# Four-layer graph network on eight cores: the spread products of the message layers contract over 32 partitions instead of 128

## The chip, the cores and the metric

The kernel runs as one program on the 8 cores of one Trainium2 chip. Each core takes 16 of the 128 graphs and shares nothing with the others. The metric is the device time of the slowest core in microseconds (us), from the start to the end of one execution.

## The reference, cut to what matters

There are 128 graphs of 64 nodes with 128 features each. Four layers follow one another, each with a residual and a layer norm. The change touches layer 0, whose inner function has two message steps, and the message half of layer 2, which in this kernel is computed with the same code:

```python
for l in range(2):                                   # layer 0: two message steps
    ai = einsum('bnd,od->bno', h, wi); aj = einsum('bnd,od->bno', h, wj)
    m = relu(ai[:, :, None, :] + aj[:, None, :, :] + b1[l])     # 64 x 64 pairs of nodes
    m = (einsum('bijd,od->bijo', m, w2[l]) + b2[l]) * adj[..., None]
    h = h + m.sum(axis=2)
# layer 1: attention scores relu(p_i + q_j) . a2 over all pairs, softmax, weighted sum
# layer 2: relu(p_i + q_j) @ W2, layer norm of each pair, sum over j weighted by adj
# layer 3: normalised adjacency, matmul, relu
```

Since the second matmul is linear, the kernel sums the rectified pairs with the weights of `adj` first and multiplies the sum by `w2` once. What costs time is the table of all pairs (i, j) of each graph: 64 x 64 x 128 values.

## The kernel before, in words

**Units.** A unit `s` is two graphs (`b` = 0, 1), 128 nodes on 128 partitions. Units 0 to 7 are the first message step, 8 to 15 the second, 16 to 23 the message half of layer 2 (`NEAR_L0` = 16, `NEAR` = 24). So the same unit of work runs 24 times on each core, and between unit 15 and unit 16 lie the attention layer and the layer norm over pairs of layer 2.

**One unit.** The partition of the pair table holds the neighbour j of one graph of a parity, the free axis holds (i, feature). The row a_i of a node has to be present on all partitions, and this is done with TensorE:
- `near_project` (L316, L280) computes a and c; ScalarE copies them out; `near_split` (POOL, L508 to L514) cuts a into three bf16 parts, high, mid and low, whose sum is a.
- `near_flatten` (L608) sends the parts through six small DMAs on SP's queue into `spread`: partition `32 q + 3 par + part` holds one part of the rows of parity `par` in quarter `q` of the nodes. Only 6 of each 32 partitions hold data, the others are zero.
- `near_spread` (L342) is the spread product: for a step `k` (0 to 3) and a graph `b` two bf16 matmuls (`h` = 0, 1), each over all 128 partitions with 512 columns, fill the two banks of the PSUM tile `wide[b]`. The stationary operand `sel[:, 2b + h, :]` is zero outside quarter `2b + h`, so that product picks one quarter and adds its three parts.
- `near_form` (DVE, L485) takes the maximum of that tile and of -c, 1024 columns, and writes half of a slot of `pairs`. There are 8 such forms in a unit, in the order (k, b).
- `near_weigh` (L355) multiplies the full slot by windows of the adjacency: four f32 products into the four 32-row strips of `sums_b`, each in two passes, so 8 matmul records.
- `near_copy_r` (ScalarE, L443) copies `sums_b` out after the fourth weighing of a unit; `near_select` (POOL) takes the own blocks; `near_gather` (L370, L372), `near_output` (L377) and `near_join` end the unit; `near_turn` (L303) transposes the new x for the second message step.

**The order on TensorE** is written by hand in `near_pe`. Step k of unit s is: spread (k, b=0); a weighing (k-2 of this unit, or k+2 of the last one when k < 2); spread (k, b=1); then one piece of other work: k=0 the output of unit s-2, k=1 a transpose, k=2 the projection of unit s+2, k=3 the gather of unit s-1.

**The waits that bind it.** Spread number n waits until form n-2 has emptied its half of `wide` (`near["maxed"] >= n - 1`). A weighing waits for both forms of its slot. The first weighing of a unit also waits for ScalarE's copy of `sums_b` of the unit before (`near["r_out"]`). The first three steps of unit 16 use `side` in place of `wide`, and their spreads stand between the products of the last tiles of layer 2 (L934).

**The constant.** `sel_d` comes from the host as f32, is loaded on ScalarE's queue at the start (`sel_f`) and is cast to bf16 by DVE (L1183), ahead of the first spread.

Of the kernel before, what the change touches and what calls it, by code (L numbers as in the profile page):

```python
# [21 lines left out]
BF16 = mybir.dt.bfloat16  # L22
# [3 lines left out]
P = 128  # L26
NB, N, D = 128, 64, 128
# [4 lines left out]
CH = 512  # L32
TILES = 4 * GU
TILE = 32 * N
RG = 32
PARTS = 3
# [85 lines left out]
def after(eng, semaphore, count):  # L122

    if count > 0:
        eng.wait_ge(semaphore, count)


def program(nc, out, x_nodes, x_feats, adj_cross, adj_diag, adj_nodes_d, adj_rows_d,
# [3 lines left out]
    def sb(name, shape, dt=F32):  # L132
        return ctx.enter_context(nc.sbuf_tensor(name, shape, dt))

    def sem(name):
        return ctx.enter_context(nc.semaphore(name))

    def sems(prefix, names):
        return {nm: sem(f"{prefix}_{nm}") for nm in names.split()}

    with ctx:
# [22 lines left out]
        ident = sb("ident", [P, P])  # L164
        ones = sb("ones", [P, 1])
        block_of = sb("block_of", [P, 4])
        sel_f = sb("sel_f", [P, 4, P])
        sel = sb("sel", [P, 4, P], BF16)
        w2_mean = sb("w2_mean", [P, 2])
        window_a2 = sb("window_a2", [P, 63])  # L170
        window_neg = sb("window_neg", [P, 2, 64])
# [10 lines left out]
        spread = sb("spread", [P, 2, 4 * CH], BF16)  # L182
# [51 lines left out]
        loaded = sems("loaded", "blocks_first block_of w0 w1 b1 rows cols ident sel x_nodes x_first x_feats blocks diag nodes adj_rows")  # L234
# [6 lines left out]
        sel_ready = sem("sel_ready")  # L241
# [8 lines left out]
        def flat_count(s):  # L250

            return FLAT * (s // 2 + 1) - (32 if s % 2 == 0 else 0)
# [66 lines left out]
        def near_in_side(s, k):  # L319

            return s == NEAR_L0 and k < 3

        def near_bank(s, k, b):
            return side if near_in_side(s, k) else wide[b]

        def near_spread(pe, s, k, b):

            n = 8 * s + 2 * k + b
            if k == 0 and b == 0:
                pe.wait_ge(flat[s % 2], flat_count(s))  # L330
                if s == 0:
                    pe.wait_ge(flat_low, 32)
            if near_in_side(s, k):
                pe.wait_ge(near["maxed"], n)
                pe.wait_ge(l2["lin_out"], 3 * NG)
                pe.wait_ge(l2["std_out"], 1)
            else:
                after(pe, near["maxed"], n - 1)
            if (s, k) == (NEAR_L0, 3):
                pe.wait_ge(l2["squared"], 2 * NG * TILES - 1 + b)  # L340
            for h in range(2):
                m = nc.tensor.matmul(near_bank(s, k, b)[:, h * CH:(h + 1) * CH], sel[:, 2 * b + h, :],  # L342
                                     spread[:, s % 2, k * CH:(k + 1) * CH], start=True, stop=True)
            m.then_inc(near["spreaded"], 1)

        def near_weigh(pe, s, k):
# [33 lines left out]
        def near_pe(pe, s, k):  # L380
            first, last = (NEAR_L0, NEAR) if l2b(s) else (0, NEAR_L0)
            early = s == NEAR_L0
            if early and k == 3:
                near_spread(pe, s + 1, 0, 0)
            elif not early and (s, k) != (NEAR_L0 + 1, 0):
                near_spread(pe, s, k, 0)
            elif early and k == 2:
                near_spread(pe, s, 3, 0)
                l2_mean(pe, NG * TILES - 1)
                near_spread(pe, s, 3, 1)  # L390
            if k >= 2:
                near_weigh(pe, s, k - 2)
            elif s > first:
                near_weigh(pe, s - 1, k + 2)
            if not early:
                near_spread(pe, s, k, 1)
            if k == 0 and s - 2 >= first:
                near_output(pe, s - 2)
            if k == 1 and NU <= s + 2 < NEAR_L0:
                near_turn(pe, s + 2)  # L400
            if k == 2 and s + 2 < last:
                near_project(pe, s + 2)
            if k == 3 and s > first:
                if s == 1:
                    pe.wait_ge(loaded["ident"], 16)
                    pe.wait_ge(loaded["w1"], 16)
                near_gather(pe, s - 1)
# [303 lines left out]
        def form_slot_free(v, *form):  # L711

            at = FORM_ORDER.index(form)
            if at < 4:
                v.wait_ge(near["weighted"], 4 * (NEAR_L0 - 1) + at + 1)
            elif FORM_ORDER[at - 4][0] == "l1":
                _, g, n = FORM_ORDER[at - 4]
                v.wait_ge(l1["scored"], scored_after(g, DVE_POS[g][n]))
            else:
                _, tile = FORM_ORDER[at - 4]  # L720
                v.wait_ge(l2["y_filled"], 2 * tile + 2)
# [455 lines left out]
        def _(v):  # L1177
# [2 lines left out]
            v.wait_ge(loaded["b1"], 16)  # L1180
            near_split(v, 0)
            v.wait_ge(loaded["sel"], 16)
            nc.vector.tensor_copy(sel[:, :, :], sel_f[:, :, :]).then_inc(sel_ready, 1)  # L1183
            nc.vector.memset(w_blocks[:, :, :].rearrange("p u c -> p (u c)"), 0.0).then_inc(consts, 1)
            nc.vector.memset(window_a2[:, :], 0.0).then_inc(consts, 1)
            nc.vector.memset(window_neg[:, :, :].rearrange("p z c -> p (z c)"), 0.0).then_inc(consts, 1)
# [102 lines left out]
        def _(act):  # L1289
            act.dma_start(x0_t[:, 0:2, :], x_feats[:, 0:2, :]).then_inc(loaded["x_first"], 16)  # L1290
            act.dma_start(rows[:, R_B1[0]:R_B1[0] + 1, :], row_pack[:, 0:1].to_broadcast([P, 1, P])) \
                .then_inc(loaded["b1"], 16)
            act.dma_start(sel_f[:, :, :], sel_d).then_inc(loaded["sel"], 16)

            act.wait_ge(built, 1)
            nc.scalar.copy(std[:, 0, 0:1], ones[:, :]).then_inc(table_in, 1)
# [235 lines left out]
def constants():  # L1532

    ident = np.eye(P, dtype=np.float32)

    sel = np.zeros((P, 4, P), np.float32)
    for q in range(P // RG):
        for par in range(2):
            for part in range(PARTS):
                sel[RG * q + PARTS * par + part, q, par * N:(par + 1) * N] = 1.0  # L1540
    block_of = np.zeros((P, 4), np.float32)
    block_of[np.arange(P), np.arange(P) % 8 // 2] = 1.0
    return {"ident_d": ident, "sel_d": sel, "block_of_d": block_of}
# [51 lines left out]
```

## Time and profile before

| what | before |
|---|---|
| median of 3 runs (lowest, highest) | 508.04 us (507.26, 508.74) |
| the profiled execution: its time, the span of its slowest core | 508.06 us, 506.3 us |
| spans of the 8 cores | 500.9 to 506.3 us |
| busy share of PE, DVE, ScalarE, POOL | 92%, 81%, 45%, 39% |
| weight loads of PE | 33% |
| mean granted clock of TensorE on the slowest core | 0.981 of 2.4 GHz |

A busy PE is not a PE at its peak, because matmuls are pipelined: a record runs from the entry of the first column to the arrival of the last result, and records overlap. How long TensorE is really taken by a product is read from the distance between the starts of products that follow each other. A clock of 1.00 is 2.4 GHz.

### The profile page before, as it was taken

Reading aid. Unit: us, or ns where it says so; the run is one execution under the profiler, and the core shown is the slowest. Engines: PE = TensorE matmul, PEld = TensorE weight load, DVE = VectorE, ACT = ScalarE, POOL = GpSimd, SP = SyncE. Lnnn points to the kernel's source line nnn. Section 1 sums busy time; section 2 is a strip of 40 time slices with the busy share of each in tenths; the row PEclk is TensorE's granted clock in tenths of the full one; section 3 lists DMA queues with packets and bytes.
Section 4 is the critical chain, followed back from the end, with each engine's and each line's share of the span. In section 5 each row is a group of like instructions: output and inputs, shape, how many; then the busy total and the mean of one; then the engine's idle time right before and its main releaser. Section 6 shows DMA issues by size and latency. Waiting matters only on the chain.

```text
span 506.3 us, 7230 instructions; the slowest of 8 cores (500.9 to 506.3 us)
## 1 busy us (share of the span) xinstructions
PE 463.6 (92%) x2666; PEld 169.2 (33%) x2666; DVE 408.2 (81%) x414; ACT 227.5 (45%) x421; POOL 195.5 (39%) x301
## 2 busy tenths in 40 slices
PE   2898999999999989869899999999999998999983
PEld 1233333333333323222233433333433323333332
DVE  5699999999999899698979654778554369999986
ACT  2013322232223426667667486766766533222323
POOL 1344677444654269797102000001014015556441
PEclk9999999999999999989999999999999999999995
DMA  4720000000000000000000000000000000000001
GB/s 105 229 78 12 10 9 10 13 12 9 9 16 9 1 1 1 1 0 2 0 1 1 0 1 0 0 1 0 1 1 8 9 4 13 8 10 11 9 0 41
DMA packets 12490, 8.19 MB, mean 16 GB/s; under 512 B 10272, under 2 KB 11168, under 8 KB 12456
## 3 DMA queue, kind: packets, MB, share of 16 engines
q1 hardware_dynamic: 11672, 6.20, 4.4%
q0 software_dynamic: 352, 1.08, 0.7%
q10 hardware_dynamic: 432, 0.46, 0.4%
q8 instruction: 21, 0.34, 0.3%
q14 instruction: 13, 0.11, 0.1%
HBM read 4.85 MB, written 0.52 MB: 11 GB/s over the span
## 4 chain that ended last, share of the span: by engine, by line
PE 69%; DVE 15%; issue 7%; ACT 5%; POOL 2%; DMA 2%; ACTq 0%; POOLq 0%; DVEq 0%
PE wide L934 20%; PE wide L342 14%; PE sums_b L355 13%; DVE pairs L485 8%; PE side L953 3%; PE sums_b L953 3%; DVE pairs L731 3%; PE misc L280 2%; PE side L670 2%; PE side L759 2%; DMA rows<-in_row_pack 1%; POOL pool_tile L742 1%; PE misc L370 1%; ACT pool_tile L941 1%; ACT pairs L919 1%
## 5 line engine op out<-in xcount | busy, mean ns | idle before, releaser
L485 DVE TENSOR_TENSOR pairs<-wide,c_neg 128x1024 f32<-128x1024 f32 x186 | 219.4, 1218 | 21.7 <-PE wide L342 20.5
L342 PE MATMUL wide<-spread,sel 128*128 128x512 bf16 x372 | 114.0, 391 | 12.9 <-DVE pairs L485 7.9
L934 PE MATMUL wide<-pairs,w 128*128 128x512 f32 x256 | 121.4, 609 | 2.3 <-ACT pool_tile L941 1.9
L908 DVE TENSOR_TENSOR pairs<-p,q 128x2048 f32<-128x2048 f32 x32 | 73.2, 2291 | 40.1 <-PE wide L934 29.3
L355 PE MATMUL sums_b<-pairs,windows 128*32 128x512 f32 x768 | 102.9, 609 | 0.5 <-DVE pairs L485 0.3
L941 ACT ACTIVATE pool_tile<-wide,cols 128x1024 f32<-128x1024 f32 x64 | 71.0, 1115 | 46.1 <-PE wide L934 45.7
L934 PEld LDWEIGHTS wide<-pairs,w 128*128 128x128 f32 x256 | 45.7, 190 | 71.0 <-issue 65.7
L342 PEld LDWEIGHTS wide<-spread,sel 128*128 128x128 bf16 x372 | 25.2, 98 | 110.2 <-DVE pairs L485 77.1
L508 POOL TENSOR_TENSOR a_full<-a_sb,rows 128x128 f32<-128x128 f32 x23 | 14.4, 625 | 89.5 <-ACT a_sb L418 89.4
L731 DVE TENSOR_TENSOR pairs<-p,wide 128x2048 f32<-128x2048 f32 x19 | 42.3, 2276 | 4.1 <-ACT wide L701 4.1
L742 POOL TENSOR_TENSOR pool_tile<-p,q 128x2048 f32<-128x2048 f32 x11 | 39.6, 3621 | 7.5 <-PE sums_b L759 3.7
L443 ACT ACTIVATE r_sb<-sums_b,block_of 128x128 f32<-128x128 f32 x92 | 26.3, 369 | 32.2 <-PE sums_b L355 32.2
L418 ACT COPY a_sb<-misc 128x128 f32<-128x128 f32 x24 | 6.4, 265 | 66.6 <-PE misc L280 53.8
L976 POOL TENSOR_TENSOR weights<-inv_rows,adj_rows 128x512 f32<-128x512 f32 x2 | 2.6, 1292 | 86.1 <-DVE inv_rows L970 86.1
L919 ACT ACTIVATE pairs<-pairs 128x2048 f32<-128x2048 f32 x17 | 32.3, 1902 | 3.4 <-DVE pairs L908 3.4
L520 POOL TENSOR_TENSOR r_half<-r_sb 128x256 f32<-128x256 f32 x23 | 16.8, 732 | 37.1 <-ACT r_sb L443 37.1
L355 PEld LDWEIGHTS sums_b<-pairs,windows 128*32 128x32 f32 x768 | 15.6, 108 | 41.5 <-issue 30.9
L548 POOL TENSOR_TENSOR x<-f_sums,o_sb 128x128 f32<-128x128 f32 x22 | 10.1, 458 | 36.5 <-ACT o_sb L455 35.9
L455 ACT COPY o_sb<-misc 128x128 f32<-128x128 f32 x22 | 5.9, 266 | 38.8 <-PE misc L377 38.8
L450 ACT COPY rt_sb<-misc 128x128 f32<-128x128 f32 x24 | 6.4, 265 | 36.4 <-PE misc L372 36.3
L747 ACT ACTIVATE pool_tile<-pool_tile 128x2048 f32<-128x2048 f32 x11 | 21.0, 1908 | 3.7 <-POOL pool_tile L742 3.6
L913 DVE TENSOR_SCALAR pairs<-pairs 128x2048 f32<-128x2048 f32 x15 | 19.1, 1275 | 0.5
(188 smaller groups left out, 514.6 us busy)
## 6 DMA issues: line engine op xcount, KB each, us to landing
spread<-parts SPq DMA_DIRECT2D x142, 16.0 KB
w<-in_mats SPq DMA_DIRECT2D x1, 768.0 KB, 8.9
rows<-in_row_pack SPq DMA_DIRECT2D x1, 640.0 KB, 7.9
adj_rows<-in_adj_rows_d POOLq DMA_DIRECT2D x1, 512.0 KB, 5.9
adj_loops<-in_adj_diag POOLq DMA_DIRECT2D x1, 512.0 KB, 6.6
x<-in_x_nodes SPq DMA_DIRECT2D x1, 512.0 KB, 8.4
x_t<-in_x_feats SPq DMA_DIRECT2D x1, 384.0 KB, 8.1
adj_blocks<-in_adj_cross SPq DMA_DIRECT2D x1, 320.0 KB, 5.7
```

The lines of the kernel that those rows point to most:

```text
L342: m = nc.tensor.matmul(near_bank(s, k, b)[:, h * CH:(h + 1) * CH], sel[:, 2 * b + h, :], spread[:, s % 2, k * CH:(k + 1) * CH], start=True ...
L355: m = nc.tensor.matmul(near_sums[32 * q:32 * q + 32, :], windows[:, s % 4, q, 32 * k:32 * k + 32], pairs[:, pairs_slot(s, k), q * CH:(q + ...
L443: m = nc.scalar.activation(r_sb[:, e, :], near_sums[:, e * D:(e + 1) * D], ACT.Copy, scale=block_of[:, e:e + 1])
L485: nc.vector.tensor_tensor(pairs[:, pairs_slot(s, k), b * 2 * CH:(b + 1) * 2 * CH].rearrange("p (i d) -> p i d", d=D), near_bank(s, k, b)[: ...
L731: nc.vector.tensor_tensor(tile_out(forms[:, form_slot("l1", g, n), :]), a, c, ALU.max).then_inc(l1["formed"], 1)
L742: nc.gpsimd.tensor_tensor(tile_out(pool_tile[:, m % 2, :]), a, c, ALU.subtract).then_inc(l1["pooled"], 1)
L747: nc.scalar.activation(pool_tile[:, m % 2, :], pool_tile[:, m % 2, :], ACT.Relu).then_inc(l1["relued"], 1)
L908: nc.vector.tensor_tensor(tile_out(forms[:, form_slot("l2", tile), :]), a, c, ALU.add).then_inc(l2["formed"], 1)
L919: nc.scalar.activation(slot, slot, ACT.Relu).then_inc(l2["relued"], 1)
L934: m = nc.tensor.matmul(wide[h][:, c * CH:(c + 1) * CH], w[:, W2C, :], forms[:, form_slot("l2", tile), (2 * h + c) * CH:(2 * h + c + 1) * C ...
L941: nc.scalar.activation(squares[:, tile % 2, h, :], wide[h][:, :], ACT.Square, bias=cols[:, C_B2C:C_B2C + 1]) \
L953: m = nc.tensor.matmul(scores[g][32 * q:32 * q + 32, :], window_mean[:, 31 - t:63 - t], squares[:, tile % 2, q // 2, (q % 2) * CH:(q % 2 + ...
```

## The change

The stationary operand `sel` loses its quarter index: all four quarters hold the same 32-row pattern one below the other, [128, 128] in place of [128, 4, 128]. Each spread product takes the 32 partitions of its own quarter from `sel` and from `spread`, not 128. The two products of a tile (`h` = 0, 1) therefore lie in different row tiles of the array, 0 and 1 for `b` = 0, 2 and 3 for `b` = 1. The number of matmuls, their columns, their destinations, all waits and the order stay as they are. The load of `sel_f` shrinks from 256 KB to 64 KB, and its cast from 512 to 128 columns.

```diff
-        sel_f = sb("sel_f", [P, 4, P])
-        sel = sb("sel", [P, 4, P], BF16)
+        sel_f = sb("sel_f", [P, P])
+        sel = sb("sel", [P, P], BF16)
...
             for h in range(2):
-                m = nc.tensor.matmul(near_bank(s, k, b)[:, h * CH:(h + 1) * CH], sel[:, 2 * b + h, :],
-                                     spread[:, s % 2, k * CH:(k + 1) * CH], start=True, stop=True)
+                of_quarter = slice(RG * (2 * b + h), RG * (2 * b + h) + RG)
+                m = nc.tensor.matmul(near_bank(s, k, b)[:, h * CH:(h + 1) * CH], sel[of_quarter, :],
+                                     spread[of_quarter, s % 2, k * CH:(k + 1) * CH], start=True, stop=True)
             m.then_inc(near["spreaded"], 1)
...
-            nc.vector.tensor_copy(sel[:, :, :], sel_f[:, :, :]).then_inc(sel_ready, 1)
+            nc.vector.tensor_copy(sel[:, :], sel_f[:, :]).then_inc(sel_ready, 1)
...
-            act.dma_start(sel_f[:, :, :], sel_d).then_inc(loaded["sel"], 16)
+            act.dma_start(sel_f[:, :], sel_d).then_inc(loaded["sel"], 16)
...
-    sel = np.zeros((P, 4, P), np.float32)
+    sel = np.zeros((P, P), np.float32)
     for q in range(P // RG):
         for par in range(2):
             for part in range(PARTS):
-                sel[RG * q + PARTS * par + part, q, par * N:(par + 1) * N] = 1.0
+                sel[RG * q + PARTS * par + part, par * N:(par + 1) * N] = 1.0
```

## Rows read from the trace of the kernel before

**Rows 1.** The cores: span and mean granted clock.
```profile
core 7: 506.3 us, clock 0.981
```

**Rows 2.** The page's chain that ended last, shares of the span by line.
```profile
PE wide L934 20%; PE wide L342 14%; PE sums_b L355 13%; DVE pairs L485 8%; PE side L953 3%; PE sums_b L953 3%; DVE pairs L731 3%; PE misc L280 2%; PE side L670 2%; PE side L759 2%; DMA rows<-in_row_pack 1%; POOL pool_tile L742 1%; PE misc L370 1%; ACT pool_tile L941 1%; ACT pairs L919 1%
```

**Rows 3.** Windows: stretch, its length, busy PE, PEld, DVE, ACT, POOL, clock, DMA.
```profile
26.50:37.80 11.30, 10.63 (x72) 3.66 (x69) 10.96 (x11) 2.42 (x9) 5.13 (x15) 1.00 0.14 44
...
100.12:110.24 10.12, 9.97 (x70) 3.71 (x68) 9.41 (x9) 2.84 (x11) 4.81 (x10) 1.00 0.06 13
...
171.00:182.30 11.30, 11.30 (x68) 3.86 (x60) 9.74 (x9) 4.58 (x12) 3.10 (x6) 1.00 0.00 0
...
448.87:458.99 10.12, 9.86 (x69) 3.56 (x67) 9.53 (x10) 2.69 (x10) 5.84 (x13) 1.00 0.05 11
```

**Rows 4.** The waits: us in total, times, longest.
```profile
DVE pairs L485 <- PE wide L342: 20.5, 50, 2.9
```

**Rows 5.** PE's timeline over one unit: start, length, line, tile.
```profile
100.10 0.59 PE L342 MATMUL wide<-spread,sel 128*128 128x512 bf16 x2
100.63 1.07 PE L355 MATMUL sums_b<-pairs,windows 128*32 128x512 f32 x8
101.62 0.60 PE L342 MATMUL wide<-spread,sel 128*128 128x512 bf16 x2
102.07 0.27 PE L303 MATMUL misc<-ident,x 128*128 128x128 f32 x1
102.49 0.60 PE L342 MATMUL wide<-spread,sel 128*128 128x512 bf16 x2 [0.15 <-DVE pairs L485]
103.05 1.06 PE L355 MATMUL sums_b<-pairs,windows 128*32 128x512 f32 x8
104.05 0.60 PE L342 MATMUL wide<-spread,sel 128*128 128x512 bf16 x2
104.49 0.38 PE L316 MATMUL misc<-w,xt_near 128*128 128x128 f32 x2
...
105.39 0.61 PE L342 MATMUL wide<-spread,sel 128*128 128x512 bf16 x2
...
107.37 0.55 PE L370 MATMUL misc<-adj_blocks,c_pos 128*128 128x64 f32 x4
...
108.03 0.59 PE L342 MATMUL wide<-spread,sel 128*128 128x512 bf16 x2
...
110.00 0.39 PE L377 MATMUL misc<-w,rt_sb 128*128 128x128 f32 x2
110.22 0.59 PE L342 MATMUL wide<-spread,sel 128*128 128x512 bf16 x2
```

**Rows 6.** The same unit, weight loads (PEld).
```profile
100.62 0.16 PEld L355 LDWEIGHTS sums_b<-pairs,windows 128*32 128x32 f32 x8 [0.42 <-issue]
101.62 0.11 PEld L342 LDWEIGHTS wide<-spread,sel 128*128 128x128 bf16 x2 [0.84 <-DVE pairs L485]
```

**Rows 7.** DVE's timeline, the same unit and one of the second step.
```profile
101.22 1.21 DVE L485 TENSOR_TENSOR pairs<-wide,c_neg 128x1024 f32<-128x1024 f32 x1
103.49 1.21 DVE L485 TENSOR_TENSOR pairs<-wide,c_neg 128x1024 f32<-128x1024 f32 x1
107.57 1.22 DVE L485 TENSOR_TENSOR pairs<-wide,c_neg 128x1024 f32<-128x1024 f32 x1 [0.31 <-PE wide L342]
...
146.31 0.28 DVE L493 BATCH_NORM_STATS2 halves<-x 128x6 f32<-128x128 f32 x1
146.51 1.23 DVE L485 TENSOR_TENSOR pairs<-wide,c_neg 128x1024 f32<-128x1024 f32 x1
```

**Rows 8.** ScalarE's timeline, the same unit: the copy of `sums_b`.
```profile
101.76 1.14 ACT L443 ACTIVATE r_sb<-sums_b,block_of 128x128 f32<-128x128 f32 x4 [1.19 <-PE sums_b L355]
```

**Rows 9.** Line 342 alone: duration in ns, minimum, median, maximum.
```profile
L342 PE MATMUL wide<-spread,sel x372: 376/379/634, 13.7 to 486.9; 128*128 128x512 bf16 x186
L342 PE MATMUL side<-spread,sel x12: 379/379/390, 395.4 to 408.6; 128*128 128x512 bf16 x12
```

## The prediction, made before the changed kernel was run

> **What bounds the kernel now.** I read the cores first: core 7 sets the time with 506.3 us of span at a clock of 0.981 [rows 1]; its execution took 508.06 us, the median of the runs is 508.04 us, so what the sum takes off one comes off the other. Then the chain that ended last: line 342, the spread products, has 14% of it and the weighings (L355) 13%, against 8% for the forms on DVE [rows 2]. DVE is 81% busy over the span, but the stage decides. The windows show it: a unit takes 10.12 us in the first message step and in layer 2's message half alike, with PE busy for 9.97 and 9.86 us of it and DVE for 9.41 and 9.53 us, at clock 1.00 [rows 3]. The chain has that same 10.12 us from unit to unit for ten units running. And DVE waits for the spreads 50 times, 20.5 us in all [rows 4], while the forms could follow each other faster. So a message unit is bound by TensorE's order of work, with DVE close behind.
>
> Busy is not enough for the account, since records overlap. From the starts of one unit [rows 5]: the two products of a spread are 0.60 - 0.38 = 0.22 us apart ([rows 5, 9]), so a spread occupies 0.43 to 0.44 us (104.05 to 104.49, where other work follows it). Spread to weighing is 0.53 us (100.10 to 100.63), which is 0.10 more: a switch between full products and products of 32 columns. I call it a switch and price it at 0.11, the length of the two weight loads that stand at that point [rows 6]. Weighing to spread is 1.00 us with the switch back (103.05 to 104.05). The other work: output 0.22 (110.00 to 110.22), projection 0.90 (104.49 to 105.39), gather 0.66 (107.37 to 108.03), and the transpose, for which no successor comes at once, half an output, 0.11. A unit is thus 4 x (0.53 + 1.00 + 0.44) + 0.22 + 0.11 + 0.90 + 0.66 = 9.77 us. The rest is the one wait for DVE: the transpose is through at 102.18, the next spread starts at 102.49, 0.31 us. 9.77 + 0.31 = 10.08, against 10.12 measured; the account closes.
>
> **What the change does to it.** *The spreads.* Two products in different row tiles with different banks can run side by side. Nothing in this trace runs in row tiles. The nearest rows are the weighings, whose products lie in four column tiles: 8 records of about 0.6 us, four tiles by two passes, fit in 1.06 us [rows 5], two passes of 0.43 to 0.44 one behind the other, so within a pass all four run at once. Bounds for a spread: 0.43 us if nothing overlaps, 0.22 if all does. I take 0.22, as the weighings do it fully. 0.21 us less, eight times a unit.
>
> The Trainium skill says the same of row tiles ("TensorE: Matmul & The Clock Gate", Part 3: matmuls in distinct row groups start some 4 ns apart); by it the pair would be 0.22 us too, and no run here has shown it yet.
>
> *The switches.* The spreads now have another tile shape than the full products too. Between spread and weighing a switch stands already. New ones come between spread and the other work: in, four times a unit, and out again after output, transpose and gather (the way out of the projection is already one, from 64-column products). Seven at 0.11 = 0.77 us. Bounds: 0 if row tiles need none, and 0.27 if the array has to run empty first: the 0.379 us record less 0.22 of columns is 0.16 of fill [rows 9], plus 0.11 of load [rows 6].
>
> *TensorE's sum after:* 4 x (0.33 + 1.00 + 0.33) + (0.22 + 0.11) + (0.11 + 0.11) + 0.90 + (0.66 + 0.11) = 8.86 us, 0.91 less.
>
> *What is late next.* Two things take over. DVE: forms in a row are 1.135 us apart (101.22 to 103.49 is two of them), 8 x 1.135 = 9.08 us, plus 0.20 where a unit also takes statistics (146.31 to 146.51), 9.28 [rows 7]. And ScalarE's copy of `sums_b`: the last weighing of a unit starts at 100.63, the copy at 101.76, it takes 1.14 us to 102.90 [rows 5, 8], and only then, at about 102.95, may the next unit's first weighing begin: 2.32 us from start to start, whatever TensorE does. Its own work between them shrinks from 2.42 us with the wait for DVE to 1.00 + 0.33 + 0.22 + 0.33 = 1.88. So 0.44 us of new wait stand behind 8.86: a unit of 9.30 us, just above both sums of DVE. Behind the waiting weighing stand the spreads (k=2, b=1) and all later ones, which is why the wait counts in full. The gain is 10.12 - 9.30 = 0.82 us a unit.
>
> *The other edits.* The `sel` load is 192 KB smaller and its cast shorter; the first spread waits for the `spread` DMAs, not for the cast, so 0; if the smaller load lets the others land earlier, at most 0.5 us. The six spreads in `side` stand between the products of layer 2, which TensorE bounds: 6 x 0.21 = 1.26 less, 12 new switches 1.32 more, 0. POOL and SP have no more work than before; in a shorter unit POOL's 4.81 us [rows 3] still leave half of it.
>
> **The sum.** Units at 10.12 us: eleven in the two message steps and four in layer 2, 15 x 0.82 = 12.3. The last two units of the second step carry the attention layer's projections and TensorE is busy for all 11.30 us of the window [rows 3]: 16 spreads x 0.21 = 3.4, less 14 switches x 0.11 = 1.5, gives 1.9. The first three units, where DVE has extra work (10.96 of 11.30 us [rows 3]): 1.0. The four outer units of layer 2's message half: 1.4. Together 16.6 us, so 508.04 - 16.6 = 491.5 us.
>
> Its own range: all at DVE's floor is 7 x 1.04 + 8 x 0.84 = 14.0 for the 15 units and some 7.0 for the rest, 487; a spread of 0.27 and dearer switches give some 0.5 a unit back, 498.
>
> **Rivals.**
> 1. *Switches between the bounds.* All 15 switches of a unit at the new price x, 8.86 + 15 (x - 0.11): at 0.15 the unit is 9.46 and more with the copy's wait in it, up to 9.8; a gain of 0.3 to 0.6 us a unit, over some 20 unit-equivalents (16.6 / 0.82) 6 to 12 us: 496 to 502. For it: a 64-column product's way back to a spread looks dearer than 0.11 in the projection. Chance 0.11. At x = 0.19 the unit is 10.1 and nothing is gained: within 0.3%, chance 0.05.
> 2. *The array runs empty at every switch of rows, the one that ends on the other side.* x = 0.27: 8.86 + 15 x 0.16 = 11.26 us a unit, 1.14 more than now, by 20 is +23: 531 us. The place is each of the 15 changes around line 342; the point from which it decides is 0.19 us. Against it: the switches in [rows 5] between 128 and 32 columns cost 0.10, less than the 0.16 of fill, so there nothing ran empty. For it: no switch of rows is in the trace. The chance is 0.10. The Trainium skill ("TensorEngine Tiling (Array Packing)", Key Properties) speaks for it: a change of tiling mode drains the engine. By that, 531; the trace disagrees for column tiles and is silent for row tiles.
> 3. *No overlap.* The pair stays 0.43, with seven new switches: 9.77 + 0.77 = 10.54, the wait for DVE shrinks to 0.09, 10.63, +0.5 a unit, 518 us. Against it: the weighings [rows 5]. Chance 0.06.
> 4. *The clock.* A maximum of 634 ns for a spread product [rows 9], against 379, shows what half the clock does to it; at the start it stands so. If 32-row products with more idle time let the granted clock fall in the message units, TensorE's 8.86 us become some 15, and the time goes beyond 590 us. For it: nothing in the stage, which is at 1.00 [rows 3]. Chance 0.02.
>
> **How the numbers follow.** Likeliest case 0.66; rivals as given. Faster by over 0.3% (1.5 us, about what can be told from no change): 0.66 + 0.11 = 0.77. Within: 0.05. Slower: 0.10 + 0.06 + 0.02 = 0.18. The range leaves the slow cases above and a few in 100 below: 486 to 509. The likeliest case alone is 487 to 498.
>
> **What would show it.** In the profile after: the two products of line 342 start at nearly one time, a pair of records lasting 0.38 to 0.40 instead of 0.60 us; the distance from spread to weighing falls from 0.53 to 0.32; spread to output or transpose is 0.33, not 0.44; a unit takes 9.3 us; in it the first weighing of a unit waits for ScalarE's r_sb, and DVE's waits for line 342 fall well below 20.5 us. A spread-to-output distance of 0.44 or more with starts close together would be rival 2; starts still 0.22 apart rival 3. I would be wrong if row tiles cost more to enter than column tiles do, and low if the sum of TensorE, having more room, lets DVE run without a gap.

## The result: 0.5% faster, where 3% was forecast

| | before | changed |
|---|---|---|
| median us (21 runs each) | 507.85 | 504.97 |
| lowest us | 506.56 | 503.31 |
| ratio to before, 95% interval | | 0.9952, 0.9936 to 0.9967 |
| spans of the 8 cores, profiled execution | 500.9 to 506.3 | 491.7 to 502.6 |

The sign is right, the size is not: 2.9 us came where 16.6 were forecast, and 504.97 lies inside the range of 486 to 509 only because slower cases had been let in. The ratio leaves out the runs that were disturbed as a whole.

**The cores tell the story first.** Core by core, span and mean granted clock of the changed kernel:

```profile
...
core 2: 502.1 us, clock 0.956
...
core 4: 493.2 us, clock 0.980
...
core 6: 502.6 us, clock 0.956
core 7: 491.7 us, clock 0.980
```

Before, all eight cores had 0.975 to 0.982 (core 7: [rows 1]). Now two cores have 0.980 and spans of 492 and 493 us, four (1, 2, 5, 6) have 0.956 to 0.959 and 502 us, and cores 0 and 3 lie between. All run one program on data of one shape, and the slowest sets the time. So two questions: what the change brings at full clock, and what takes the clock.

**One unit at full clock**, TensorE of core 7 after; it answers [rows 5]:

```profile
94.22 0.39 PE L343 MATMUL wide<-spread,sel 32*128 32x512 bf16 x2
94.54 0.49 PE L378 MATMUL misc<-w,rt_sb 128*128 128x128 f32 x2
94.96 0.39 PE L343 MATMUL wide<-spread,sel 32*128 32x512 bf16 x2
95.28 1.07 PE L356 MATMUL sums_b<-pairs,windows 128*32 128x512 f32 x8
96.28 0.39 PE L343 MATMUL wide<-spread,sel 32*128 32x512 bf16 x2
96.60 0.33 PE L303 MATMUL misc<-ident,x 128*128 128x128 f32 x1
97.07 0.39 PE L343 MATMUL wide<-spread,sel 32*128 32x512 bf16 x2
97.70 1.06 PE L356 MATMUL sums_b<-pairs,windows 128*32 128x512 f32 x8 [0.25 <-ACT r_sb L444]
98.70 0.39 PE L343 MATMUL wide<-spread,sel 32*128 32x512 bf16 x2
99.02 0.49 PE L316 MATMUL misc<-w,xt_near 128*128 128x128 f32 x2
99.44 0.66 PE L280 MATMUL misc<-w,xt_near 128*64 128x128 f32 x8
100.03 0.39 PE L343 MATMUL wide<-spread,sel 32*128 32x512 bf16 x2
```

Two products now take 0.39 us together, where they took 0.60, and one alone takes 0.385: they overlap wholly. Spread to weighing is 0.32 us (94.96 to 95.28), it was 0.53. The wait that was to be late next is there: the first weighing, at 97.70, waits for ScalarE's copy, which ends at 97.56:

```profile
96.42 1.14 ACT L444 ACTIVATE r_sb<-sums_b,block_of 128x128 f32<-128x128 f32 x4 [1.08 <-PE sums_b L356]
```

What differs is the other work. Output to spread is 0.42 us, not 0.22 + 0.11; the record of its two passes grew from 0.39 to 0.49. A full product behind a product of another shape has 0.10 us more inside it, on top of the 0.10 to 0.11 for each passage. The kernel before shows this already: a projection on core 6 takes 0.49 us where it stands behind a weighing (407.38) and 0.38 behind a spread (416.62):

```profile
407.38 0.49 PE L316 MATMUL misc<-w,xt 128*128 128x128 f32 x2
...
416.62 0.38 PE L316 MATMUL misc<-w,xt 128*128 128x128 f32 x2
```

The length of a unit stands in the chain of core 7 as the distance between two such waits:

```profile
87.56 0.39 ACT r_sb L444
97.18 0.39 ACT r_sb L444
106.80 0.39 ACT r_sb L444
```

9.62 us a unit; 10.12 before [rows 3], 9.30 forecast.

**The clock.** Three windows of core 6 and, below, the same work on core 7, which does it 4 us sooner; they answer [rows 3]. The columns are the length, busy PE, PEld, DVE, ACT, POOL, the granted clock, DMA:

```profile
408.00:413.00 5.00, 3.13 (x28) 0.58 (x20) 4.05 (x5) 1.21 (x5) 1.52 (x4) 1.00 0.09 20
414.00:423.00 9.00, 9.00 (x44) 4.14 (x44) 5.67 (x6) 1.63 (x6) 6.57 (x12) 0.50 0.04 9
428.00:438.00 10.00, 9.35 (x71) 3.24 (x74) 9.76 (x11) 2.75 (x11) 6.02 (x13) 1.00 0.04 10
```

```profile
404.00:409.00 5.00, 3.13 (x28) 0.57 (x20) 4.05 (x5) 1.20 (x5) 1.51 (x4) 1.00 0.09 20
410.00:419.00 9.00, 8.64 (x69) 3.83 (x65) 8.87 (x9) 3.19 (x11) 7.03 (x13) 1.00 0.06 13
```

Both cores have TensorE busy for 3.13 us of those 5, since DVE does reciprocals there and TensorE waits for it. Core 6 then has half the clock, 1.2 GHz, for some 10 us, core 7 keeps 2.4. In the nine microseconds core 6 does 44 of TensorE's products and core 7 does 69. The timeline of core 6 shows the wait ahead of the fall and the longer products behind it:

```profile
412.76 0.39 PE L343 MATMUL wide<-spread,sel 32*128 32x512 bf16 x2 [1.55 <-DVE pairs L486]
413.07 1.33 PE L356 MATMUL sums_b<-pairs,windows 128*32 128x512 f32 x8
414.33 0.61 PE L343 MATMUL wide<-spread,sel 32*128 32x512 bf16 x2
414.87 0.80 PE L316 MATMUL misc<-w,xt 128*128 128x128 f32 x2
```

Such stretches come at three places, each behind a wait for DVE: near 27 us (unit 1; cores 2, 5, 6), near 410 (unit 17; all but cores 4 and 7) and near 465 (unit 22; the same six). The waits ahead of the falls differ in length: on core 6 they are 0.65 and 0.56 us near 27, 1.55 near 412 and 1.11 near 468. The kernel before has waits at these places too, a little shorter (0.45, 1.29 and 0.88 us on core 6), and no low stretch in any message unit on any of its eight cores:

```profile
414.64 0.61 PE L342 MATMUL wide<-spread,sel 128*128 128x512 bf16 x2 [1.29 <-DVE pairs L485]
```

At the start too the full clock comes later. On core 7 the first weighing at full clock (1.06 us; at half clock one takes 1.94) begins at 26.53 us, 14.7 after the first spread; before, it began at 23.67, 10.0 after the first spread. The column of the clock says 1.00 for that time in both, so only the length of the products tells it.

### The profile page after: what moved, and what is told of

It is laid out like the page before. It is cut to its first block, busy times and chain, and to the rows that moved or that the text cites. A ratio compares the mean times of both kernels' runs of the same rounds, so it can differ in the third digit from the quotient of the medians.

```text
span 502.6 us, 7230 instructions; the slowest of 8 cores (491.7 to 502.6 us)
## 1 busy us (share of the span) xinstructions
PE 451.5 (90%) x2666; PEld 161.8 (32%) x2666; DVE 407.3 (81%) x414; ACT 227.4 (45%) x421; POOL 195.8 (39%) x301
## 4 chain that ended last, share of the span: by engine, by line
PE 75%; DVE 9%; ACT 8%; issue 5%; DMA 2%; POOL 2%; ACTq 0%; POOLq 0%; DVEq 0%
PE wide L935 21%; PE sums_b L356 18%; PE wide L343 9%; DVE pairs L486 4%; PE side L954 3%; PE sums_b L954 3%; PE misc L280 3%; ACT r_sb L444 3%; PE misc L371 3%; PE side L671 2%; PE side L760 2%; PE misc L316 2%; PE misc L378 2%; PE sums_b L760 1%; DMA rows<-in_row_pack 1%
## 5 line engine op out<-in xcount | busy, mean ns | idle before, releaser
L935 PE MATMUL wide<-pairs,w 128*128 128x512 f32 x256 | 122.8, 615 | 2.3 <-ACT pool_tile L942 1.9
L356 PE MATMUL sums_b<-pairs,windows 128*32 128x512 f32 x768 | 107.3, 632 | 4.9 <-ACT r_sb L444 4.2
L343 PE MATMUL wide<-spread,sel 32*128 32x512 bf16 x372 | 74.6, 402 | 16.3 <-DVE pairs L486 11.3
L343 PEld LDWEIGHTS wide<-spread,sel 32*128 32x128 bf16 x372 | 17.7, 91 | 117.4 <-DVE pairs L486 82.2
```

What stands on the lines that cost most here:

```text
L356: m = nc.tensor.matmul(near_sums[32 * q:32 * q + 32, :], windows[:, s % 4, q, 32 * k:32 * k + 32], pairs[:, pairs_slot(s, k), q * CH:(q + ...
L935: m = nc.tensor.matmul(wide[h][:, c * CH:(c + 1) * CH], w[:, W2C, :], forms[:, form_slot("l2", tile), (2 * h + c) * CH:(2 * h + c + 1) * C ...
```

## The experiments

Each ran beside the kernel before on the same chip. "Low stretch" is one at clock 0.50 in a message unit; other ones, ahead of the first rise of the clock, in the attention part and in the last 20 us, every kernel has.

**1. Both products in one row tile**, which takes the overlap away and leaves the 32 rows. Half of the spreads take the wrong quarter.

```diff
-                of_quarter = slice(RG * (2 * b + h), RG * (2 * b + h) + RG)
+                of_quarter = slice(RG * 2 * b, RG * 2 * b + RG)
```

> Both products of a spread take the same 32 partitions (quarter 2b), so they lie in one row tile and cannot overlap; half of the spreads take another quarter's rows, so the output isn't the reference's. Everything else as in the changed kernel. Theory (overlap pays, the switches of rows cost, and some cores lose it again by a lower clock): starts of the two products 0.22 us apart, spread to weighing 0.53, a unit about 9.62 + 8 x 0.21 - 0.25 (the wait for the copy of sums_b gone) = 11.0 us at full clock, over 20 units some 28 us more than the changed kernel's undisturbed cores: 518 to 525 us; and no stretch at half the clock in the message units, since TensorE waits less. Rival (32-row products as such lower the clock, however little TensorE waits): stretches at clock 0.50 in the message units on some cores here too, and 525 to 535 us. Rival (row tiles cost nothing to switch): a unit of 10.2 us and the time of the kernel before.

Measured: 704.19 us, ratio 1.387 (1.384 to 1.391), far beyond every figure expected. In the profiled execution (688.27 us) one core, 6, kept its clock in the message units:

```profile
core 2: 686.4 us, clock 0.709
...
core 6: 524.4 us, clock 0.982
```

Core 6 in its timeline:

```profile
83.85 0.60 PE L343 MATMUL wide<-spread,sel 32*128 32x512 bf16 x2
84.38 0.49 PE L378 MATMUL misc<-w,rt_sb 128*128 128x128 f32 x2
84.81 0.60 PE L343 MATMUL wide<-spread,sel 32*128 32x512 bf16 x2
85.33 1.07 PE L356 MATMUL sums_b<-pairs,windows 128*32 128x512 f32 x8
```

There the pair is 0.60 again, spread to weighing 0.52, and a unit 10.89 us, as the theory of full clock had it (11.0). The overlap is worth 10.89 - 9.62 = 1.27 us a unit, and without it the change is a loss even at full clock: (10.89 - 10.12) x 20 = 15 us. But core 2 fell to 0.50 at 31 us and stayed there to 294 us, through 13 units in which TensorE hardly waits. Six cores fell in unit 17, where a wait of 1.34 us stands, and had half the clock for 123 to 130 us. So the theory that only waits matter fell here: on core 2, units made of 32-row products did not win the clock back 13 times in a row.

**2. Half of the products, over 128 partitions**, the kernel before with the second product left out after unit 0.

```diff
-            for h in range(2):
+            for h in range(2 if s == 0 or near_in_side(s, k) else 1):
```

> The kernel before with all products over 128 partitions, but after unit 0 only the first of the two products of each spread (except the six in the side tile); the other half of the tile keeps old values, so half of the pairs aren't the reference's. It frees the same 0.22 us a spread as the change does, with no 32-row products and no new switches. Theory (freed time on TensorE plus DVE's extra work lets the clock fall): units of 9.3 us or a little less, DVE or the copy of sums_b bound, and stretches at clock 0.50 in the message units on some cores, as in the changed kernel; cores without them at a span of 487 to 489 us, cores with them 5 to 10 us more. Rival (32-row products let the clock fall): the same units and no such stretch on any core, 489 to 491 us in all.

Measured: 486.76 us, ratio 0.958 (0.956 to 0.960). One unit of core 7:

```profile
85.57:94.61 9.04, 8.46 (x60) 3.17 (x59) 9.04 (x9) 2.83 (x13) 4.80 (x10) 1.00 0.05 12
```

TensorE is busy for the same share as in the changed kernel (8.46 of 9.04 us, there 9.35 of 10.00), DVE all the time, and no core has a low stretch. Yet all eight have the very wait of the changed kernel in unit 17, here on core 6:

```profile
402.15 0.39 PE L342 MATMUL wide<-spread,sel 128*128 128x512 bf16 x1 [1.55 <-DVE pairs L485]
```

So neither the freed time nor the wait of 1.55 us takes the clock by itself, where all products have full rows. 9.04 us is also what DVE alone allows; the forecast had read 9.08 from [rows 7].

**3. Full rows in units 0 to 2 and 16 to 23**, 32 rows in the others, same result.

```diff
+                at = slice(0, P) if s < 3 or s >= NEAR_L0 else slice(RG * (2 * b + h), RG * (2 * b + h) + RG)
-                ... sel[:, 2 * b + h, :], spread[:, s % 2, k * CH:(k + 1) * CH] ...
+                ... sel[at, 2 * b + h, :], spread[at, s % 2, k * CH:(k + 1) * CH] ...
```

> Same result as the reference. Products over 128 partitions in units 0 to 2 and 16 to 23, over 32 partitions in units 3 to 15 only. Theory (the loss against the forecast is the half-clock stretches in units 0 to 2, 16 to 18 and 21 to 23 of some cores): none of those stretches, units 3 to 13 at 9.6 us, about 10 x 0.5 + 2 = 7 us less than before on every core: 500 to 502 us and a ratio of 0.985 to 0.990, faster than the changed kernel although half as many units have the new form. Rival (the clock falls by chance anywhere in message units with 32-row products): stretches at half clock in units 3 to 15, time 503 to 508.

Measured: 501.39 us, ratio 0.9879 (0.9860 to 0.9898), no low stretch, spans 496.0 to 499.6. As the theory had it: with 13 of 24 units in the new form it beats the kernel with all 24.

**4. Products that fill the waits.** The changed kernel and 24 full products (the recorded expectation says 27; the edit and every core's trace have 24) of constants into an unused bank, ahead of steps whose spread waits for DVE:

```diff
+FILLS = {(0, 2): 2, (0, 3): 2, (1, 0): 2, (1, 2): 2, (1, 3): 2, (2, 2): 1, (2, 3): 3,
+         (17, 1): 1, (17, 2): 5, (22, 3): 4}
...
+            for _ in range(FILLS.get((s, k), 0)):
+                nc.tensor.matmul(sums_a, fill_w[:, 0:P], fill_w[:, :], start=True, stop=True)
```

> Same result as the reference. The changed kernel with 27 products more, 128 partitions by 512 columns in bf16, of constants into an unused PSUM bank, put where TensorE waits for DVE in units 0, 1, 2, 17 and 22. Theory (the clock falls on some cores because TensorE waits there longer than before): the stretches at half clock in the message units vanish on most cores, all cores at 492 to 495 us of span, 494 to 497 us in all, a ratio of 0.973 to 0.978. Rival (32-row products everywhere let the clock fall, not the waits): the stretches stay and the time is 504 to 507 us.

Measured: 498.27 us, ratio 0.9823 (0.9793 to 0.9853): 1.8% faster than before and 6.7 us under the changed kernel. Where TensorE had waited 1.55 us, core 0 shows:

```profile
409.11 1.25 PE L390 MATMUL side<-fill_w 128*128 128x512 bf16 x5
410.48 0.39 PE L349 MATMUL wide<-spread,sel 32*128 32x512 bf16 x2
```

No low stretch is left on any core of the profile, and the spans lie between 492.6 and 495.5 us. The single runs reach from 496.8 to 501.5, so in some of them one may remain. The size is a little short of what was expected (0.973 to 0.978). That filling the waits takes away the low stretches is shown.

**5. The same fillers over 32 partitions.**

```diff
-                nc.tensor.matmul(sums_a, fill_w[:, 0:P], fill_w[:, :], start=True, stop=True)
+                nc.tensor.matmul(sums_a, fill_w[0:RG, 0:P], fill_w[0:RG, :], start=True, stop=True)
```

> As the run with the filler products, at the same places and of the same count and columns, but each filler contracts over 32 partitions, not 128. Theory (32-row products keep the clock up less well than 128-row ones, whatever time they take): the stretches at clock 0.50 in the message units are back on some cores, 500 to 505 us. Rival (only the idle time of TensorE counts): none of them, 495 to 498 us, as with the full fillers.

Measured: 499.63 us, ratio 0.9837 (0.9815 to 0.9859). Between the two expectations and nearer to the rival: seven of eight cores have spans of 493.5 to 497.5 us and no low stretch in units 0 to 2 or 16 to 23; core 0 has one at 157 us. The eighth, core 7, has 510.6 us in this execution of 512.47 us. It does not reach full clock before 67 us, though the column of the clock says 1.00 from the start:

```profile
63.80 1.94 PE L362 MATMUL sums_b<-pairs,windows 128*32 128x512 f32 x8
...
67.08 1.06 PE L362 MATMUL sums_b<-pairs,windows 128*32 128x512 f32 x8 [0.81 <-ACT r_sb L456]
```

Six of the other cores have their first weighing at full clock at 30 to 32 us; with the full fillers it comes at 21 to 27 us on all eight. So in the waits of units 17 and 22 a 32-row filler does what a full one does, and at the start it does less, in one profiled execution of each. In time the two aren't told apart: the intervals overlap.

**6 and 7. The projection ahead of the first weighing**, on top of the fillers, to put work into the wait for the copy; in all units, and only where no transpose stands ahead.

```diff
+            ahead = k == 2 and s + 2 < last        # in 7: and (s + 2 < NU or s > NEAR_L0)
+            if ahead:
+                near_project(pe, s + 2)
             if k >= 2:
                 near_weigh(pe, s, k - 2)
```

> The filler kernel, and in step k=2 the projection of unit s+2 stands ahead of the first weighing, in all units. Theory (0.25 us of each unit is the wait of the first weighing for the copy of sums_b, and the projection fills it): a unit falls from 9.62 to about 9.37 us, 20 x 0.25 = 5 us, 492 to 495 us; less in the second message step, where the projection waits for the copy of the transpose behind the same copies on ScalarE. Rival (DVE is then late, since the second spread of k=2 comes 0.8 us later): no change against the filler kernel, 497 to 499 us.

> As the reordered filler kernel, but only where the projection does not wait for a transpose (units 0 to 5 and 17 to 21); elsewhere the order of the change. By the theory 10 units x 0.25 = 2.5 us less than the filler kernel, 494 to 497 us; by the rival no change, 497 to 499.

Measured: 506.96 us (ratio 0.9981, 0.9967 to 0.9994) and 503.21 us (0.9915, 0.9894 to 0.9935). Both are slower than the fillers alone, by 8.7 and 4.9 us. The rival was right, and its price was set too low: DVE's timeline of core 6, with the edit in all units, shows the new wait, once a unit:

```profile
82.33 9.14 DVE L501 TENSOR_TENSOR pairs<-wide,c_neg 128x1024 f32<-128x1024 f32 x8 [0.77 <-PE wide L349]
92.24 4.62 DVE L501 TENSOR_TENSOR pairs<-wide,c_neg 128x1024 f32<-128x1024 f32 x4 [0.77 <-PE wide L349]
```

A unit takes 9.91 us, 0.29 more. Low stretches came back as well, near 44 and 160 us, where there are no fillers.

**8. Contraction over 64 partitions**, both products in one row tile of 64.

```diff
+                at = slice(2 * RG * b, 2 * RG * b + 2 * RG)
```

> Same result as the reference, no fillers. Each spread product contracts over the 64 partitions of its own half; the two of a tile lie in the same row tile of 64, so they don't overlap. Theory (the clock follows how many rows the products fill, and a switch of rows costs 0.11 us into and 0.20 out of it): units of 10.8 to 11.0 us at full clock, cores without low stretches at 520 to 526 us of span, and low stretches fewer and shorter than with both products in one row tile of 32, where seven of eight cores had them. Rival (any row tile lets the clock fall alike): the spans as there, 570 to 690 us.

Measured, in one execution: 542.97 us, spans 522.4 to 541.2 us, a unit 10.91 us on core 6. At full clock it is the twin of run 1 (10.89 us). The low stretches are there on six cores, all of them behind a wait of 1.33 us in unit 17 that run 1 has too (1.34), but they last 7 to 37 us, where run 1 had 123 to 130 us at this place and up to 263 us elsewhere. So with the same unit and the same passages, products over 64 rows lose far less clock than over 32, as far as one execution shows it. The kernel before, over 128 rows, loses none, but it has fewer passages too.

**9. The changed kernel again**, on the same chip as the three that follow.

> The changed kernel once more, on the same chip as the three beside it, unedited. 503.5 to 505.5 us in the median, a ratio of 0.993 to 0.997; one or more cores with stretches at clock 0.50 in the message units.

Measured: 504.96 us, ratio 0.9959 (0.9937 to 0.9981). Low stretches on six cores, at 408 to 423 us, on five of them at 463 to 475 too, and on one at 158 us.

**10. The load of the constant as it was**, all else as changed.

```diff
-                m = nc.tensor.matmul(..., sel[of_quarter, :], ...)     # sel [128, 128]
+                m = nc.tensor.matmul(..., sel[at, 2 * b + h, :], ...)  # sel [128, 4, 128]
```

> The changed kernel with the selection constant as it was, [128, 4, 128], loaded and cast in full; the products take their 32 rows out of it. It undoes the smaller load alone. Theory: the smaller load is worth nothing, 504 to 506 us. Rival (the smaller load lets the first spread start up to 1.9 us sooner): 506 to 507 us.

Measured: 505.77 us, ratio 0.9966 (0.9943 to 0.9988), the same as run 9 within the intervals. The smaller load is worth nothing that can be measured. The start of the first spread varies from core to core anyhow, from 11.5 to 13.7 us before and from 11.8 to 13.3 after.

**11. Half of the products, over 32 partitions**, the changed kernel with the edit of run 2.

> The changed kernel, but after unit 0 only the first of the two 32-row products of each spread (except the six in the side tile); half of the pairs keep old values and aren't the reference's. It differs from the run with half of the 128-row products by the rows alone. Theory (the second product of a pair is wholly hidden, and it is the 32 rows that let the clock fall): the units of 9.62 us of the changed kernel, to 0.03 us, and stretches at clock 0.50 in the message units, as many as there or more: 503 to 520 us. Rival (the second product costs TensorE something, or the freed time is what counts): units under 9.55 us, no such stretches, 492 to 494 us.

Measured: 533.34 us in the median of four runs, from 516.34 to 537.96, with another set of cores at a low clock in each. Against run 2 the columns and the places are the same and the rows differ, and with the rows the passages between shapes: 46.6 us between the medians, 29.6 for the shortest of the four. Core 1, which kept its clock most of the time, shows the unit:

```profile
87.54 0.39 PE L343 MATMUL wide<-spread,sel 32*128 32x512 bf16 x1
87.85 0.33 PE L303 MATMUL misc<-ident,x 128*128 128x128 f32 x1
88.32 0.39 PE L343 MATMUL wide<-spread,sel 32*128 32x512 bf16 x1
88.96 1.06 PE L356 MATMUL sums_b<-pairs,windows 128*32 128x512 f32 x8 [0.25 <-ACT r_sb L444]
```

One product takes 0.39 us and starts its successors where two did; a unit is 9.60 us against 9.62. The second product of a pair costs nothing: this is what full overlap means. TensorE is recorded busy for 9.21 us of such a unit, a larger share than in run 2, so idle time is not what sets the two apart. And core 0 shows what the rows do to the clock:

```profile
400.00:420.00 20.00, 17.02 (x100) 6.36 (x104) 16.11 (x16) 4.94 (x15) 8.68 (x17) 0.80 0.04 9
420.00:440.00 20.00, 20.00 (x76) 6.92 (x69) 11.20 (x11) 3.32 (x13) 5.81 (x12) 0.50 0.03 7
440.00:460.00 20.00, 18.73 (x71) 5.14 (x70) 12.51 (x12) 3.88 (x15) 6.27 (x13) 0.50 0.03 6
```

TensorE is busy for all of 420 to 440 us, at half the clock, and does not get it back.

**12. One more filler in each unit**, 32 rows, ahead of the first weighing.

```diff
+            if k == 2 and s not in (NEAR_L0, NEAR - 1):
+                nc.tensor.matmul(sums_a, fill_w[0:RG, 0:P], fill_w[0:RG, :], start=True, stop=True)
             if k >= 2:
                 near_weigh(pe, s, k - 2)
```

> Same result as the reference. The filler kernel with one more filler product in each unit, 32 partitions by 512 columns, ahead of the first weighing, where TensorE waits 0.25 us for the copy of sums_b. Theory (it lies in that wait and costs nothing, and it keeps TensorE busier): units stay at 9.62 us, the last low stretches go, 496.5 to 498 us. Rival (the 0.22 us fit badly, or the low stretches left have another cause): 498.5 to 500 us.

Measured: 499.11 us, ratio 0.9838 (0.9819 to 0.9857). The theory's first half holds: a unit stays at 9.62 us. The rows show where the filler went:

```profile
87.33 0.39 PE L349 MATMUL wide<-spread,sel 32*128 32x512 bf16 x2
87.55 0.37 PE L405 MATMUL side<-fill_w 32*128 32x512 bf16 x1
87.96 1.07 PE L362 MATMUL sums_b<-pairs,windows 128*32 128x512 f32 x8
```

Its second half fell: one core still has a low stretch, at 158 us, and the time is no less than in run 4. Runs 4, 5 and 12 aren't told apart; run 4 has the lowest median, and it beats both kernels.

## Why the prediction was wrong, by its own steps

**The overlap: right.** 0.22 us a pair, taken from the weighings, is measured twice, by the pair's record of 0.39 us and by run 11.

**The switches: right in number, mis-sized.** Seven new ones at 0.11 us were put down. Each passage through full products costs up to 0.11 us more, inside the first product: output 0.42 us to the next spread for 0.33 forecast, gather 0.87 for 0.77, projection 1.01 for 0.90, transpose 0.26 for 0.22 (the last from run 1, where nothing waits behind it). That is 0.34 us; the spreads themselves gave 0.01 each back. TensorE's sum is 4 x (0.32 + 1.00 + 0.32) + 0.42 + 0.26 + 1.01 + 0.87 = 9.12 us in place of 8.86. Spread over the 15 switches of a unit that is 0.13 us each, so the cores at full clock are a mild case of rival 1.

**What is late next: right, and mis-sized.** The forecast let the first weighing begin 0.05 us after the copy of `sums_b` ends and so 2.32 us after the last weighing. It begins 0.14 us after it (97.56 to 97.70) and 2.42 us after the last weighing (95.28 to 97.70). The rows before have the same: 102.90 to 103.05, and 2.42 us from 100.63 to 103.05 [rows 5, 8]. The spread ahead of it waits 0.21 us for DVE (transpose at 96.60, through at 96.86, spread at 97.07), but that lies inside the 2.42 us and costs nothing by itself. The other work, from the first weighing of a unit to its last, was 8.86 - 1.88 = 6.98 us in the forecast and is 9.12 - 1.90 = 7.22 us. 7.22 + 2.42 = 9.64, against 9.62 measured: 0.24 us above the forecast of 9.30 from the switches and 0.10 from the copy. The unit gained 0.50 us where 0.82 was forecast. With the prediction's own 20 unit-equivalents that is 10 us: 498 us. The cores that kept their clock bear it out: from the first spread to the end core 4 takes 493.2 - 13.3 = 479.9 us and core 7 491.7 - 11.8 = 479.9; before, core 7 took 506.3 - 13.7 = 492.6 and core 6 500.9 - 11.5 = 489.4, so 10 to 13 us, although the full clock comes later at the start.

**The other edits: right.** The load was put down at nothing, and run 10 finds nothing.

**The clock: the step that failed.** It stood as rival 4 with a chance of 0.02, "for it: nothing in the stage, which is at 1.00". That reading took the clock of the stage as given. What the runs showed in its place: units with 32-row products hold the clock less well and win it back later than the same columns over 128 or 64 rows do (run 11 against run 2, run 1 against run 8), and where a wait of 0.6 to 1.6 us for DVE stands in such units, some cores lose it for 7 to 10 us. Over 128 rows the same 1.55 us cost nothing (run 2). Filling those waits (run 4) or keeping full rows there (run 3) brings the cores back together. The rival was also wrongly priced: it took the clock as lost for whole stages, above 590 us, while the changed kernel loses it in three short places, some 7 us in the end. Run 1 shows that the other price exists.

**The two together.** 508.0 less 10 is 498, which run 4 reaches (498.27); the low stretches add the 6.7 us between run 4 and 504.97. The forecast of 491.5 missed 6.5 us by the switches and the copy, and as much again by the clock.

**The slow rivals.** That the array runs empty at each switch of rows didn't happen: spread to weighing is 0.32 us, 0.10 over the columns. The Trainium skill has it that a change of tiling mode drains the engine ("TensorEngine Tiling (Array Packing)", Key Properties); with the forecast's own 0.27 for an empty array the distance would be 0.49, an estimate, and the trace disagrees. Into a full product the passage costs 0.10 and 0.10 more inside it, 0.20 together, still under the 0.27; whether part of that is the array running empty no run here tells.

The Trainium skill also has it that products in distinct row groups run at once ("TensorE: Matmul & The Clock Gate", Part 3); the pair's 0.39 us agrees.

**What stays open.** Why one core falls and another keeps its clock with the same work ahead of it (cores 6 and 7 above) no run here settles. Nor was it settled whether it is the rows alone: runs 2 and 11 differ in the passages between shapes too, and run 8, which differs from run 1 in the rows alone, is one execution. In time full fillers and 32-row ones weren't told apart. Shortening the copy of `sums_b` itself wasn't tried.

## What to carry to other kernels

Products of 32 rows in different row tiles overlap wholly, so a pair costs what one does; count each passage from them into f32 full products at 0.1 us more than the plain switch. When a change lets TensorE fill fewer rows, look at the granted clock of every core, not only of the slowest, and at each wait over half a microsecond in the new stage; a few products of constants put there can be worth more than the next reordering. Read the slack of a second engine before work is moved ahead of what feeds it: filling 0.25 us of wait on TensorE gave DVE a wait of 0.77 us, and a unit took 0.29 us more.

## What the runs showed of the hardware that had not been expected

- The same columns over 32, 64 and 128 rows hold the clock differently. Both products in one row tile of 32: a core at 0.50 from 31 to 294 us. Of 64: 7 to 37 us at a time. Over 128: none in the message units, even with half of the products left out and behind a wait of 1.55 us.
- The recorded clock doesn't always tell. In run 1 core 3 is given as 0.986 over a span of 638 us, while its spread products took 602 ns in the median, as at half the clock; the length of a known product is the surer sign:

```profile
core 3: 638.0 us, clock 0.986
```

```profile
L343 PE MATMUL wide<-spread,sel x372: 374/602/629, 12.2 to 618.5; 32*128 32x512 bf16 x186
```
- A third 32-row product, in another row tile than the pair ahead of it, starts 0.22 us behind the pair (run 12: 87.33 to 87.55), not beside it as the two of the pair do; a product of another shape starts 0.10 us later than that (0.32).
